# A linear-attention and ternary-FFN layer on eight cores: the order of projections, logarithms and a decay product

## The chip, the cores and the metric

One Trainium2 chip, eight cores, one batch element each (a sequence of 4096 tokens of 1024 channels). No core needs another. The metric is device time in microseconds of the slowest core. A core has a matmul engine (TensorE; PE in the profile, its weight loads PEld), VectorE (DVE), ScalarE (ACT), GpSimd (POOL) and SyncE (SP, which only issues DMAs here). Each engine runs its own instruction list in order; semaphores order them against one another.

## The reference

x is normalized (layernorm without scale), and the output is x + attention(xn) + ffn(xn).

The attention has 16 heads of 64. With q, k, v = xn W_q, xn W_k, xn W_v and gates aK = sigmoid(xn Wg_K + 3), aC = sigmoid(xn Wg_C + 3), a recurrence over the tokens keeps three 64x64 states per head:

```
C'  = aC[:, None] * C;            kC = k @ C'
G   = aK[:, None] * G  + outer(k, kC)
S   = outer(aK, aK) * S + outer(k, k)
C   = C' + outer(q, v)
out = q @ (S @ C - G)             # then @ W_o
```

The FFN is gelu(xn T(W1)^T + b1) T(W2)^T + b2, where T rounds a weight, divided by the mean magnitude of its matrix, to -1, 0 or 1.

## The kernel before

**Chunks.** The recurrence is computed in 32 chunks of 128 tokens (`CH = 32`). Gates enter as logarithms: for a chunk, e_scr = exp(-(xn Wg + b)) and sp = ln(1 + e_scr) (the softplus, L819) give minus the log of the sigmoid; a matmul with a triangular matrix ("cum") sums it over the tokens, and exponentials of plus and minus that sum (EA, IAKp for K's gates, ERKn, IRZ for C's) scale q and k on VectorE. `of_k(c)` makes Kp (in IAKp) and X (in Xs) from them, `of_c(c)` makes Z, PR and Kn. IAKp and IRZ are then transposed by DMA into Kt and Zt.

**Steps and gaps.** TensorE's list for a chunk (L721 to L726) is eight steps: A, B, C, D (`step_a` to `step_d`) for the first eight heads (g = 0), then the same for the other eight (g = 1). The steps depend on one another through masks and products on VectorE, so between them stand "gaps", filled with dense units for a later chunk that `gap_units(c, CH)` lists by hand:

- `("g", n, 0 or 1, h)`: half h of the K or C gate projection of chunk n (one bias matmul and eight of 512 columns)
- `("cum", n, 0 or 1, h)`: half of the running sum, four matmuls
- `("q", i, u)` and `("k", i, u)`: a quarter of Q or K for the pair i of chunks (16 matmuls of 256 columns)
- `("v", n, h)`: half of V, eight matmuls; `("wo", n, h)`: half of the output projection
- `("col", n)`: one matmul that spreads the decay of a whole chunk over the columns; GpSimd prepares its operand R_sb (L497)
- `("f1", f)`: FFN units in the last two chunks

Even and odd chunks have different gaps. In an odd chunk c the gates of chunk c+1 come in gap 2 (K's, two halves) and gap 3 (C's first half, cum 0 of K, C's second half, cum 1 of K), V and C's sums in gaps 4 and 5, and half of the output projection with "col" in gap 6.

**Two banks.** All dense units write two PSUM banks in turn, pD[0] and pD[1]. Unit i waits until unit i-2 was read (L516 to L521): by ScalarE's eviction (semaphore s_ev), or, for "col", by VectorE's `decay` product (s_ss).

**ScalarE** evicts the units in TensorE's order (`evict`), evicts Wn after step C and attn after step D, runs `softplus` as a pass over 1024 columns, and the rstd of the next norms. In the chunk loop (L866 to L886) the softplus of a gate is kept in `late` and run at the next step, behind that step's Wn or attn eviction (L870 to L876); ahead of it stand this step's weight operation and rstd.

**Weight operations.** W1 and W2 pass through in 128 steps spread over the chunks by `tern_slots`: first 64 sums of magnitudes (`sums`, ScalarE, L832), from about 590 us on the rounding (`to_int` on VectorE L1000, `from_int` on ScalarE L839, `clip` L1006), then a store. In odd chunks they stand at steps 1, 2, 3, 5 and 7. Their tiles (wstage) are loaded by SyncE.

**VectorE** (L1064 to L1087) runs each step's products, then norms, `of_k`, `of_c` and `decay` of the next chunk, then its weight operation. `step_d` adds and scales the three states (L983 to L995); in an odd chunk `decay(c + 1)` stands behind it at step 7.

**The start.** GpSimd issues the six projection weights in the order wgk, wgc, wq, wk, wv, wo, 4 MB each in HBM, converted to bf16 on the way (L488). TensorE runs `first_units`: transposes of xn for chunks 0 and 1, gates and sums of chunk 0, Q and K of pair 0, V of chunk 0, col. Only then chunk 0's step A begins. Gap 0 and gap 1 of chunk 0 hold the gates of chunk 1. Step B reads Kt (L635), step C's second half V (L663), step D's end Zt (L699). SyncE issues in order: the first x, constants, biases; then it waits for wk (L360), loads x of chunks 2 and 3, and after s_Kp and s_Z transposes Kt and Zt of chunk 0 (L363, L364), then the first weight tiles and the store of xn.

**The FFN** follows the chunks (`tensor_b`) and is TensorE's alone, with weights that DMA transposes bring in during the last chunks.

## Time and profile before

| | |
|---|---|
| median of 3 runs | 2037.98 us (2034.76 to 2236.71) |
| profiled execution | 2036.05 us, span of its slowest core (core 0) 2034.5 us |
| spans of the 8 cores | 2017.2 to 2034.5 us |
| TensorE matmuls / weight loads | 1908.0 us (94%) / 1233.7 us (61%) of the span |
| VectorE / ScalarE / GpSimd | 810.9 (40%) / 887.2 (44%) / 42.8 us (2%) |
| chain that ended last | PE 77%, ACT 6%, DMA 6%, issue 4%, DVE 3% of the span |

The profile is of one execution on the slowest core. "Busy" is the share in which an engine worked; on TensorE the ends of matmuls are modelled, so 94% busy is not 94% of peak. The chain is followed back from the last instruction to what released each one. The attention part lasts to about 1160 us, the FFN from there to the end.

### The profile page before, as it was taken

What the parts mean: (1) busy time and instruction counts of PE and PEld (TensorE: products, weight loads), DVE (VectorE), ACT (ScalarE), POOL (GpSimd) and SP (SyncE); (2) the same over time, 40 slices, a digit from 0 to 9 for tenths busy, and PEclk for the clock granted to TensorE, in tenths of its full rate; (3) what the DMA queues carried; (4) which work ended last, traced back from release to release, by engine and by line L of the source; (5) the groups of instructions that cost most, each with busy time, mean ns of one, the idle gap of its engine ahead of it and who ended that gap; (6) DMA issues with size and microseconds to landing.
All of it is one profiled execution on the core that took longest, in us unless ns stands there. A gap on an engine that the chain in (4) does not pass through costs nothing.

```text
span 2034.5 us, 45862 instructions; the slowest of 8 cores (2017.2 to 2034.5 us)
## 1 busy us (share of the span) xinstructions
PE 1908.0 (94%) x18096; PEld 1233.7 (61%) x18096; DVE 810.9 (40%) x1435; ACT 887.2 (44%) x1672; POOL 42.8 (2%) x43
## 2 busy tenths in 40 slices
PE   3789999999999999988999999999999999999999
PEld 1456556665666456645665766666666666666664
DVE  1255556565567676766675321111111101111110
ACT  3255666566555656565655332222222222222220
POOL 1000000000000000000000000000000000000000
PEclk8889999999999999999999999999999999999999
DMA  9944455344544665565548961111211121111111
GB/s 166 192 128 137 121 141 138 110 124 136 151 121 136 171 188 146 137 171 147 141 114 143 165 177 54 51 63 63 63 63 63 63 63 37 48 63 53 53 53 42
DMA packets 227847, 223.41 MB, mean 110 GB/s; under 512 B 172564, under 2 KB 172724, under 8 KB 227640
## 3 DMA queue, kind: packets, MB, share of 16 engines
q1 hardware_dynamic: 221256, 207.38, 38.3%
q0 software_dynamic: 6384, 13.11, 4.1%
q8 instruction: 150, 2.46, 0.5%
q14 instruction: 57, 0.47, 0.1%
HBM read 142.33 MB, written 49.28 MB: 94 GB/s over the span
## 4 chain that ended last, share of the span: by engine, by line
PE 77%; ACT 6%; DMA 6%; issue 4%; SPq 3%; DVE 3%; another core or an unknown queue 0%; ACTq 0%; POOL 0%; DVEq 0%; POOLq 0%
PE pD L562 12%; PE pD L758 11%; PE pB L740 10%; PE pU L740 10%; PE pD L543 9%; PE pS L758 5%; PE pT L758 5%; PE pD L593 4%; DMA wstage<-w 2%; DMA wq_sb<-wq 2%; SPq L267 2%; PE pD L558 1%; ACT spC L819 1%; PE pD L571 1%; ACT wstage L832 1%
## 5 line engine op out<-in xcount | busy, mean ns | idle before, releaser
L898 ACT ACTIVATE h_fm<-pU,b_sb 128x256 bf16<-128x256 f32 x240 | 113.7, 474 | 482.2 <-PE pU L740 482.2
L740 PE MATMUL pU<-xn_fm,W1T 128*128 128x256 bf16 x1920 | 229.8, 273 | 3.1 <-ACT h_fm L898 3.1
L740 PE MATMUL pB<-xn_fm,W1T 128*128 128x256 bf16 x1920 | 230.3, 273 | 0.0
L740 PEld LDWEIGHTS pU<-xn_fm,W1T 128*128 128x128 bf16 x1920 | 188.1, 98 | 28.4 <-issue 3.4
L740 PEld LDWEIGHTS pB<-xn_fm,W1T 128*128 128x128 bf16 x1920 | 188.4, 98 | 22.4
L898 ACT ACTIVATE h_fm<-pB,b_sb 128x256 bf16<-128x256 f32 x240 | 113.7, 474 | 96.1 <-PE pB L740 96.1
L800 ACT ACTIVATE e_scr<-pD 128x512 f32<-128x512 f32 x128 | 76.3, 597 | 153.0 <-PE pD L562 151.6
L1113 DVE TENSOR_TENSOR outB_sb<-pT,xB_sb 128x512 f32<-128x512 f32 x16 | 11.1, 691 | 320.9 <-PE pT L758 320.9
L562 PE MATMUL pD<-wv_sb,xn_fm 128*128 128x512 bf16 x512 | 122.5, 383 | 13.5 <-ACT V_tm L794 6.7
L562 PE MATMUL pD<-wgc_sb,xn_fm 128*128 128x512 bf16 x512 | 132.2, 405 | 0.0
L952 DVE TENSOR_TENSOR M_sb<-pU,consts_s 128x512 bf16<-128x512 f32 x128 | 82.4, 685 | 117.1 <-PE pU L651 117.1
L543 PE MATMUL pD<-xn_fm,wq_sb 128*128 128x256 bf16 x1024 | 123.0, 278 | 6.2 <-DMA wq_sb<-wq 3.7
L593 PE MATMUL pD<-wo_sb,attn 128*128 128x512 bf16 x512 | 118.3, 379 | 6.4 <-ACT V_tm L794 5.9
L543 PE MATMUL pD<-xn_fm,wk_sb 128*128 128x256 bf16 x1024 | 119.5, 276 | 4.2 <-DMA wk_sb<-wk 4.2
L562 PE MATMUL pD<-wgk_sb,xn_fm 128*128 128x512 bf16 x512 | 122.2, 382 | 0.0
L758 PE MATMUL pD<-W2Ta,h_fm 128*128 128x512 bf16 x512 | 115.7, 379 | 0.0
L543 PEld LDWEIGHTS pD<-xn_fm,wq_sb 128*128 128x128 bf16 x1024 | 98.6, 99 | 21.4 <-issue 8.4
L543 PEld LDWEIGHTS pD<-xn_fm,wk_sb 128*128 128x128 bf16 x1024 | 98.8, 99 | 19.6 <-issue 4.4
L952 DVE TENSOR_TENSOR U_sb<-pU,consts_s 128x512 bf16<-128x512 f32 x128 | 82.0, 681 | 62.2 <-PE pU L606 61.2
L1113 DVE TENSOR_TENSOR outB_sb<-pD,xB_sb 128x512 f32<-128x512 f32 x32 | 22.1, 692 | 198.9 <-PE pD L758 198.9
L1094 DVE TENSOR_TENSOR xB_sb<-xB_sb,yp_sb 128x1024 f32<-128x1024 f32 x32 | 39.1, 1222 | 130.6 <-DMA yp_sb<-ypart 130.5
L562 PEld LDWEIGHTS pD<-wgc_sb,xn_fm 128*128 128x128 bf16 x512 | 52.5, 103 | 62.4 <-issue 13.2
(137 smaller groups left out, 2943.8 us busy)
## 6 DMA issues: line engine op xcount, KB each, us to landing
wstage<-w SPq DMA_DIRECT2D x128, 512.0 KB, 4.9
x_sb<-x SPq DMA_DIRECT2D x32, 512.0 KB, 4.5
xB_sb<-x SPq DMA_DIRECT2D x32, 512.0 KB, 5.8
y<-outB_sb SPq DMA_DIRECT2D x32, 512.0 KB, 3.0
ypart<-out_sb SPq DMA_DIRECT2D x32, 256.0 KB, 3.9
w1scr<-wout SPq DMA_DIRECT2D x32, 256.0 KB, 5.2
w2scr<-wout SPq DMA_DIRECT2D x32, 256.0 KB, 5.0
yp_sb<-ypart SPq DMA_DIRECT2D x32, 256.0 KB, 5.4
```

The costliest lines, as they stand in the source:

```text
L267: e.dma_start(w2_piece(f, 0, D), dw2s[:, 128 * f:128 * (f + 1)], transpose=True).then_inc(q_w2t, 16)
L543: mm = e.matmul(out[:, 256 * b:256 * (b + 1)], w[:, D * k + 128 * j:D * k + 128 * (j + 1)], xn_fm[cc % 2][:, 256 * k:256 * (k + 1)], start ...
L558: e.matmul(out[:, :], sel[u[2]], bias[:, 512 * h:512 * (h + 1)], start=True, stop=False, skip_group_check=True)
L562: mm = e.matmul(out[:, :], xn_fm[(cc // 2) % 2][:, at:at + 128], W[n][:, D * k + 512 * h:D * k + 512 * (h + 1)], start=(kind == "v" and k ...
L593: mm = e.matmul(out[:, :], attn[cc % 2][:, 128 * k:128 * (k + 1)], W["wo"][:, D * k + 512 * h:D * k + 512 * (h + 1)], start=(k == 0), stop ...
L740: mm = e.matmul(f1_banks[fc % 4][:, 0:256], w1_piece(fc, k), xn_fm[t % 2][:, 256 * k:256 * (k + 1)], start=(k == 0), stop=(k == 7), skip_g ...
L758: mm = e.matmul(f2_banks[r][:, :], h_fm[p % 2][:, at:at + 128], w2_piece(fc, 512 * (r % 2), 512), start=(fc == 0), stop=(fc == 31), skip_g ...
L800: e.activation(e_scr[:, 512 * h:512 * (h + 1)], src[:, :], AF.Exp, scale=-1.0).then_inc(s_ev, 1)
L898: e.activation(h_fm[p % 2][:, 256 * fc:256 * (fc + 1)], f1_banks[fc % 4][:, 0:256], AF.Gelu, bias=b1_sb[:, fc:fc + 1]).then_inc(s_h, 1)
L952: return e.tensor_tensor(four(dst, 128), four(src[:, :], 128), mask[:, None, :].to_broadcast([128, 4, 128]), ALU.mult)
L1094: e.tensor_tensor(xc, xc, yp_sb[:, (m % 2) * D:(m % 2 + 1) * D], ALU.add).then_inc(s_half, 1)
L1113: e.tensor_tensor(outB[:, (m % 2) * D + at:(m % 2) * D + at + 512], f2_banks[r][:, :], xB[:, (m % 4) * D + at:(m % 4) * D + at + 512], ALU ...
```

## The change

Four edits:

- V of chunk 0 leaves the units ahead of the loop and stands at the end of chunk 0's gap 1.
- K's weight is loaded ahead of Q's, and K of pair 0 is projected ahead of Q. SyncE waits for wq where it waited for wk, that is still for the fourth weight. `of_k` gets a wait for Q's last eviction between its first and second product.
- In the chunk loop `softplus` runs directly behind the gate's second exponential, except at steps 1 and 5 (`s % 4 == 1`), where it stays late. Even chunks have their K gates at step 0 and C gates at step 1, odd chunks at steps 2 and 3.
- In odd chunks `decay(c + 1)` stands ahead of `step_d` of step 7 on VectorE.

```diff
--- before.py
+++ after.py
@@ -39,6 +39,9 @@
         gaps = [k[0:2], k[2:4], gk, [gc[0], cum[0][0], gc[1], cum[0][1]], [v[0], cum[1][0]],
                 [v[1], cum[1][1]], wo[0:1] + col, wo[1:2]]
 
+    if c == 0:
+        gaps[1] = gaps[1] + [("v", 0, 0), ("v", 0, 1)]
+
     def there(u):
         if u[0] in ("q", "k"):
             return u[1] < CH // 2
@@ -60,8 +63,8 @@
     out = [("tp", cc, h) for cc in range(2) for h in range(2)]
     out += [("g", 0, 0, 0), ("g", 0, 0, 1), ("cum", 0, 0, 0), ("cum", 0, 0, 1)]
     out += [("g", 0, 1, 0), ("g", 0, 1, 1), ("cum", 0, 1, 0), ("cum", 0, 1, 1)]
-    out += [("q", 0, u) for u in range(4)] + [("k", 0, u) for u in range(4)]
-    return out + [("v", 0, 0), ("v", 0, 1), ("col", 0)]
+    out += [("k", 0, u) for u in range(4)] + [("q", 0, u) for u in range(4)]
+    return out + [("col", 0)]
 
 
 class Dense:
@@ -109,7 +112,7 @@
     dxn = nc.dram_tensor("xnpart", [NT * 128, 2 * D], BF16, kind="Internal")
     dw1s = nc.dram_tensor("w1scr", [FF, D], BF16, kind="Internal")
     dw2s = nc.dram_tensor("w2scr", [D, FF], BF16, kind="Internal")
-    wnames = ["wgk", "wgc", "wq", "wk", "wv", "wo"]
+    wnames = ["wgk", "wgc", "wk", "wq", "wv", "wo"]
     dws = {n: nc.dram_tensor(n, [D, D], F32, kind="ExternalInput") for n in wnames}
     dw1 = nc.dram_tensor("w1", [FF, D], F32, kind="ExternalInput")
     db1 = nc.dram_tensor("b1", [FF], F32, kind="ExternalInput")
@@ -357,7 +360,7 @@
                     e.dma_start(wstage[0][at:at + 1, :], dbgk.ap()[None, :]).then_inc(q_bg, 16)
                     e.dma_start(wstage[0][at + 1:at + 2, :], dbgc.ap()[None, :]).then_inc(q_bg, 16)
                 e.dma_start(b1_st[:, :], db1.ap().rearrange("(c p) -> c p", p=128)).then_inc(q_b1, 16)
-                e.wait_ge(q_w["wk"], 16)
+                e.wait_ge(q_w["wq"], 16)
                 load_x(2)
                 load_x(3)
                 turn_kp(0)
@@ -877,7 +880,10 @@
                         for u in gaps[s]:
                             evict(u)
                             if u[0] == "g" and u[3] == 1:
-                                late = u
+                                if s % 4 == 1:
+                                    late = u
+                                else:
+                                    softplus(u)
                         if tern_at.get((c, s), 64) < 64:
                             sums(tern_at[(c, s)])
                         elif tern_at.get((c, s), 64) > 64:
@@ -924,6 +930,7 @@
                     e.wait_ge(s_ev, max(dense.ev[("cum", c, 0, 1)], dense.ev[("k", c // 2, 3)]))
                     e.tensor_tensor(four(IAKp[w][:, :], 128), of_chunk(K_fm, c), four(IAKp[w][:, :], 128),
                                     ALU.mult).then_inc(s_Kp, 1)
+                    e.wait_ge(s_ev, dense.ev[("q", c // 2, 3)])
                     e.tensor_tensor(four(Xs[w][:, :], 128), of_chunk(Q_fm, c), four(EA[:, :], 128),
                                     ALU.mult).then_inc(s_X, 1)
                     e.tensor_copy(EAst[w][:, :], last(EA)).then_inc(s_eaL, 1)
@@ -1065,6 +1072,8 @@
                     nxt = c + 1 < CH
                     ln = first_ln(c, CH)
                     for s in range(8):
+                        if c % 2 == 1 and s == 7 and nxt:
+                            decay(c + 1)
                         (step_a, step_b, step_c, step_d)[s % 4](c, s // 4)
                         if ln is not None and s in (0, 2):
                             stats(ln + s // 2)
@@ -1082,8 +1091,6 @@
                                 of_k(c + 1)
                             elif s == 6 and nxt:
                                 of_c(c + 1)
-                            elif s == 7 and nxt:
-                                decay(c + 1)
                         tern(c, s)
 
             def vector_b(e):
```

## Rows read from the trace of the kernel before

**Rows 1.** stretches: length, busy us by engine, granted clock, DMA share, GB/s
```profile
300.00:400.00 100.00, 95.14 (x1181) 62.73 (x1181) 59.97 (x112) 60.87 (x119) 3.56 (x3) 1.00 0.47 127
...
1300.00:2034.00 734.00, 730.61 (x4942) 483.28 (x4940) 96.47 (x104) 187.08 (x395) 0.00 (x0) 1.00 0.17 55
```

**Rows 2.** list of TensorE waits: total us, times, longest us
```profile
PE pD L571 <- ACT spK L819: 25.4, 15, 3.8
PE pD L571 <- ACT spC L819: 16.6, 15, 2.1
...
PE pD L558 <- DVE SS L947: 9.2, 15, 0.7
```

**Rows 3.** timeline, core 0, 60 to 98 us: start, duration, instruction, [idle, releaser]
```profile
61.31 0.93 SPq L300 DMA_DIRECT2D x_sb<-x  x2
61.43 9.51 PE L543 MATMUL pD<-xn_fm,wk_sb 128*128 128x256 bf16 x64 [4.19 <-DMA wk_sb<-wk]
...
72.50 1.63 SPq L321 DMA_TRANSPOSE Kt<-IAKp  x1
...
77.02 5.04 PE L562 MATMUL pD<-wv_sb,xn_fm 128*128 128x512 bf16 x16 [6.09 <-DMA wv_sb<-wv]
...
90.60 0.64 PE L640 MATMUL pT<-U_sb,Kt 128*64 128x128 bf16 x8 [3.31 <-DMA Kt<-IAKp]
...
96.56 0.40 PE L651 MATMUL pU<-F_sb,IRZ 64*128 64x128 bf16 x8
```

**Rows 4.** timeline, core 2, 60 to 98 us
```profile
68.61 1.46 SPq L321 DMA_TRANSPOSE Kt<-IAKp  x1
...
88.97 0.41 PE L640 MATMUL pT<-U_sb,Kt 128*64 128x128 bf16 x8 [0.55 <-DMA Kt<-IAKp]
```

**Rows 5.** DMA queues, 76 to 86 us: packets, MB, share of engines
```profile
q0 software_dynamic: 787, 1.61, 99.0%
q1 hardware_dynamic: 674, 0.17, 13.4%
```

**Rows 6.** DMA issues, 62 to 73 us: KB each, us to landing
```profile
x_sb<-x SPq DMA_DIRECT2D x1, 512.0 KB, 11.6
```

**Rows 7.** timeline, gaps 3 and 4 of an odd chunk, 336 to 347 us
```profile
337.66 0.60 ACT L800 ACTIVATE e_scr<-pD 128x512 f32<-128x512 f32 x1
...
338.41 0.38 PE L558 MATMUL pD<-bias,consts_s 128*128 128x512 bf16 x1 [0.31 <-ACT e_scr L800]
...
341.58 0.60 ACT L809 ACTIVATE IAKp<-pD 128x512 bf16<-128x512 f32 x1
...
343.09 1.16 ACT L819 ACTIVATE spC<-e_scr,cbias 128x1024 bf16<-128x1024 f32 x1
...
344.13 0.61 ACT L794 ACTIVATE V_tm<-pD 128x512 bf16<-128x512 f32 x1
...
345.39 1.90 PE L562 MATMUL pD<-wv_sb,xn_fm 128*128 128x512 bf16 x8
...
346.18 0.68 DVE L925 TENSOR_TENSOR IAKp<-K_fm,IAKp 128x1024 bf16<-128x1024 bf16 x1
```

**Rows 8.** timeline, gap 3 of two later odd chunks
```profile
736.22 1.15 ACT L839 ACTIVATE wout<-wstage,cbias 128x1024 bf16<-128x1024 f32 x1 [1.24 <-DVE wstage L1000]
...
947.27 0.58 PE L571 MATMUL pD<-consts_s,spK 128*128 128x128 bf16 x4 [3.84 <-ACT spK L819]
```

**Rows 9.** timeline, VectorE at step 7 of an odd chunk
```profile
753.78 0.42 DVE L983 TENSOR_TENSOR sumst<-pB,SCG 128x256 f32<-128x256 f32 x1 [0.18 <-PE pS L711]
```

**Rows 10.** engine times by stretch, as rows 1, around two stalls
```profile
602.00:609.00 7.00, 6.08 (x34) 2.96 (x35) 1.55 (x4) 3.75 (x7) 0.00 (x0) 0.51 0.75 217
...
739.50:746.30 6.80, 5.26 (x43) 2.64 (x44) 2.82 (x5) 5.54 (x9) 1.06 (x1) 1.00 0.82 231
```

**Rows 11.** list of cores: span, mean granted TensorE clock
```profile
core 0: 2034.5 us, clock 0.983
...
core 5: 2017.2 us, clock 0.991
```

## Prediction

> **What bounds the kernel.** I read the stretches of the span first, then TensorE's list of waits, then the instructions around each wait that the change touches. Between 300 and 400 us TensorE works 95.14 us of 100, and from 1300 to 2034 us, in the FFN, 730.61 of 734 [rows 1]. So the change can only give back what TensorE idles in the attention part, up to about 1120 us, plus what a half-speed clock costs after a stall. The list of waits names the holes it aims at: 25.4 us for the logarithm of K's gates (spK), 16.6 us for that of C's (spC), 9.2 us for the decay product (SS), 15 times each [rows 2]. Together 51 us, 2.5% of the run, is the most these edits could remove; most of it is not removable, as the next parts show.
>
> **Decay ahead of the state update** (odd chunks, step 7). The first gate matmul of the next chunk writes the bank that decay(c+1) reads. That product now stands before five state products instead of behind them. Its input, the "col" matmul, comes ahead of TensorE's whole step 7, so it finds its data ready and the wait goes: -9.2 us [rows 2]. What it displaces: the state update starts up to 0.69 us later. VectorE idles only 0.18 us ahead of it in the later chunks [rows 9], so some 0.4 us of delay shows there, but the total work up to the next U_sb is the same, and TensorE reads the state only in the second step of the next chunk. Cost 0.
>
> **spK's logarithm directly behind its exponentials.** In odd chunks it stood behind the weight operation of step 2 and the attention eviction of step 3. What is late next: the second C-gate group waits for the first one's exponential, because the two pD banks alternate. Where ScalarE has no idle time in between, putting the logarithm first only reorders a full queue: the exponential still starts at 337.66 and that group's bias matmul at 338.41 [rows 7], gain 0. Where ScalarE idles, waiting for a weight tile, the logarithm moves into the hole. Seven odd chunks are of that kind, between 139 and 947 us; the last of them is the longest stall, 3.84 us, and the smallest hole of ScalarE in the seven is 1.24 us, above the logarithm's 1.16 [rows 7, 8]. So 7 x 1.15 = -8.0 us. The rest of each stall (the exponential behind the weight operation) stays. The next norm's rstd also moves 1.15 us back; its reader on VectorE stands behind five state products and the transposed xn is wanted a chunk later: 0.
>
> **spC's logarithm, step 3 of odd chunks.** It now precedes the two exponentials of cum(0,1) and the weight operation. Before: logarithm at 343.09, V's eviction 344.13 to 344.74, the second V group at 345.39 because the cumulative matmuls and step B stand between [rows 7]. After, cum(1,0) no longer waits for it, but ScalarE's total is unchanged, V's eviction still ends at 344.74, and the second V group needs its bank. A release takes 0.15 us (338.26 to 338.41 [rows 7]), so it starts at 344.89: 0.5 us earlier, not 1.16. 14 odd chunks have a weight operation there (the last has none): -7.0 us. A new wait on V_tm of about 0.5 us should appear. K's decay exponentials end 1.16 us later; VectorE wants them 4.0 us after they end (342.18 to 346.18 [rows 7]), so that is hidden.
>
> **The start: K first, V inside chunk 0.** wk and wq are equal in size, so the fourth weight still lands just before 61.3. K's product is through long before that, but SyncE still waits for the fourth weight and issues the two x loads from 61.31 to 62.24 [rows 3], so the transpose Kt goes out at 62.3 instead of 72.50. It does not land 10 us earlier. On core 2 it was issued 3.9 us earlier than on core 0 and its reader started only 1.6 us earlier [rows 3, 4]; and between 76 and 86 us the transposes sent 674 packets of some 250 bytes beside 787 weight packets of 2 KB [rows 5]. At 67 to 73 packets a microsecond the 256 KB need 14 us as long as weights load. The x loads are ahead of it in the same queue and take until about 73 (11.6 us from issue for the second [rows 6]). I take a landing that lets step B start near 88.1 instead of 90.60: -2.5.
> The Trainium skill (DMA: Bandwidth & Descriptors, section "Queues, rings and completion order") says that an engine takes the queues with work in turns, packet by packet, and consumes a ring in order. By this rule Kt waits for the x loads and then shares with the weights, as I take it; the packet counts agree with the turns.
> Against that stands V: its 16 matmuls ran from 77.02 to 82.06, ahead of the Kt wait, which covered them. Now they stand behind it, in gap 1, at two groups of some 1.8 us [rows 3, 7]: +3.6. TensorE will idle from about 80 to 88 us, so it may run longer at half speed behind the wait than now, when it idled 3.31 us there; one group of eight more at half speed costs another 1.8, and I take half, +0.9. Start together +2.0 us: **a loss**. Bounds: if step B starts 18.1 us after Kt's issue as in [rows 3], that is at 80.4, -10.2 + 3.6 = -6.6; if it lands no earlier, +3.6 and 1.8 of clock, +5.4. I take a value near the second because core 2's row is the nearest.
> Wait instructions added (Q's eviction, 32 on VectorE) are met long before, since cum(c,0) is evicted after Q of its pair: 0. Zt, the first weight tiles and the xn store queue on SyncE behind Kt; they come no later, 0.
>
> **Clock.** Stalls drop the granted clock. Around one of the seven spK stalls, from 602 to 609 us, it was 0.51, the level of 1.2 GHz; behind another, from 739.5 to 746.3, it stayed at 1.00 [rows 10]. Over the run core 0 was granted 0.983 and core 5 0.991, and the spans differ by 17.3 us [rows 11]; 0.008 of 2034 us is 16 us of full-speed time. The seven stalls shorten by 1.15 us and are cut in two by cum(0,0). I take a third of the 16 back: -5.
> The Trainium skill (TensorE: Matmul & The Clock Gate, section "Why this matters for your kernels") asks to avoid idle gaps between matmul bursts, since the clock halves after them; it speaks against the long idle that the start gets, and for the shorter stalls behind it. Rows 10 agree on the direction in one stall of two.
>
> **End of the attention part.** Weight transposes for the FFN start when late attention units are through and have their own length; part of the gain of the last pair may come back as a wait: +0.5.
>
> Sum: -9.2 - 8.0 - 7.0 + 2.0 - 5 + 0.5 = -26.7 us. The profiled execution took 2036.05 us, so 2009.4; the median shown is 1.9 us above it, and I forecast **2010 us**, 1.4% faster.
>
> **Rivals.**
> A, renaming only. The two logarithms free nothing, as ScalarE's queue is full wherever it matters and each wait moves to the next reader: the 15.0 us stay, 2025 us. For: the first-half pairs, where exactly that happens for spK. Against: the hole of [rows 8].
> B, the clock recovers wholly: 16 instead of 5, 1999 us. For: one of the two stalls in [rows 10] left the clock alone. Against: the longest still measures 3.84 - 1.15 = 2.7 us.
> C, Kt lands in its uncontended order, its reader 18.1 us after issue: -6.6 instead of +2.0, 2001 us. Against: core 2.
> D, slower. spC's logarithm ahead of cum(0,1)'s exponentials makes IAKp late, then VectorE's product, then the transposes and the next chunk's step A. It decides once the 1.16 us exceed the 4.0 us of slack [rows 7]. If there were none: 15 x 1.16 = +17.4, and the 15.0 us of both logarithms not gained: 2010 + 32.4 = 2042 us, 0.2% slower.
>
> **Chances.** Forecast 0.62, A 0.14, B 0.11, C 0.08, D 0.03, B and C together (1990) 0.02. A measurement of this kernel tells about 2% (41 us; faster means below 1997) from no change. Faster needs B and C together, or B and a little more: 0.07. Slower by over 2% has no mechanism with such a price: 0.01. The range reaches to B and C below and A above: 1999 to 2025.
>
> **What would show it.** The SS wait gone from TensorE's list. spC's wait near 0.2 us each, with a V_tm wait of 0.5 us in its place. spK's wait near 0 but e_scr's up to 1.5 to 3 us in six chunks. One long Kt wait of 7 to 8 us near 88, step C of chunk 0 at 98.5 instead of 96.56 [rows 3]. Fewer half-clock stretches after 130 us. The forecast is wrong if step C starts before 94, if the V_tm wait is absent, or if the step from one pair to the next shrinks by less than 1 us.

## The result and the profile after

The changed kernel took 2009.53 us, the median of 4 runs (2006.2 to 2014.3), against 2034.76 for the kernel before in the same comparison: the ratio is 0.9875, with a 95% interval of 0.985 to 0.990. Some executions of this program are slowed by a lower clock on one die or on both, and every time, ratio and mean given here is of executions that were not. The forecast was 2010 us in a range of 1999 to 2025. It held, but its terms missed in opposite directions, as is shown below.

The list of cores of the kernel after (span, mean granted TensorE clock) stands against [rows 11], where core 0 had 2034.5 us at 0.983 and core 5 had 2017.2 at 0.991:

```profile
core 0: 2002.1 us, clock 0.991
...
core 4: 2004.7 us, clock 0.990
core 5: 1996.3 us, clock 0.992
```

Every core is faster, core 0 by 32.4 us and core 5 by 20.9. The slowest core is now core 4, and its 2004.7 us are 29.8 less than core 0's before. Between the fastest and the slowest core lay 17.3 us before and lie 11.0 now, but that is of these two executions: over 31 executions of the kernel before the distance is 16.6 us on the mean, over the 4 of the kernel after 14.8.

TensorE's waits after the change, core 1 (engine, line, what was waited for: total us, times, longest):

```profile
PE pD L561 <- ACT e_scr L803: 18.4, 15, 2.9
...
PE pD L565 <- ACT V_tm L797: 10.8, 28, 0.5
...
PE pT L643 <- DMA Kt<-IAKp: 6.6, 1, 6.6
PE pD L574 <- ACT IAKp L812: 6.5, 14, 0.5
...
PE pD L574 <- ACT spK L822: 2.1, 1, 2.1
PE pD L574 <- ACT spC L822: 2.1, 1, 2.1
```

and of the kernel before, the same core (what is L561 after is L558 there, three lines less):

```profile
PE pD L571 <- ACT spK L819: 19.7, 15, 3.1
PE pD L571 <- ACT spC L819: 18.3, 15, 2.1
PE pD L558 <- DVE SS L947: 9.2, 15, 0.7
PE pD L562 <- ACT V_tm L794: 6.7, 15, 0.5
...
PE pD L558 <- ACT e_scr L800: 5.0, 15, 0.7
```

Three things are to be seen. The wait for the decay product SS, 9.2 us, is gone. The waits for the two logarithms are down to one of 2.1 us each, the one at the start, but most of what they held came back under other names: spK's 19.7 and e_scr's 5.0 became e_scr's 18.4 and 2.1, and spC's 18.3 became 2.1, 6.5 for IAKp and 4.1 more for V_tm (10.8 less 6.7). And there is a new single wait of 6.6 us for Kt.

How spC's wait was divided is seen in gaps 3 and 4 of an odd chunk, core 1 of the kernel after (start, duration, instruction, [idle, releaser]):

```profile
333.77 1.15 ACT L822 ACTIVATE spC<-e_scr,cbias 128x1024 bf16<-128x1024 f32 x1
...
335.30 0.59 ACT L812 ACTIVATE IAKp<-pD 128x512 bf16<-128x512 f32 x1
335.78 1.06 ACT L835 ACTIVATE wstage<-wstage 128x1024 f32<-128x1024 f32 x1
...
336.14 0.38 PE L574 MATMUL pD<-consts_s,spC 128*128 128x128 bf16 x4 [0.43 <-ACT IAKp L812]
...
336.82 0.59 ACT L797 ACTIVATE V_tm<-pD 128x512 bf16<-128x512 f32 x1
...
337.56 1.89 PE L565 MATMUL pD<-wv_sb,xn_fm 128*128 128x512 bf16 x8 [0.35 <-ACT V_tm L797]
```

Against [rows 7] the logarithm stands ahead of the two exponentials of a sum (EA, at 334.82, and IAKp) and of the weight operation, so spC is long ready when TensorE wants it. What TensorE waits for instead is the bank: 0.43 us until the second exponential has read it, then 0.35 us for V's eviction, which still stands behind the weight operation. One wait of 1.16 us (18.3 less 2.1, by 14) became two of 0.78 together.

The start, core 0 of the kernel after, against [rows 3]:

```profile
61.15 1.49 SPq L324 DMA_TRANSPOSE Kt<-IAKp  x1
...
85.98 0.64 PE L643 MATMUL pT<-U_sb,Kt 128*64 128x128 bf16 x8 [8.38 <-DMA Kt<-IAKp]
...
97.70 0.40 PE L654 MATMUL pU<-F_sb,IRZ 64*128 64x128 bf16 x8
```

Kt was issued 11.4 us earlier than before and its reader started 4.6 us earlier. Yet step C began 1.1 us later, since V stands between the two now. Before, Kt's reader started 18.1 us after the issue; now it is 24.8.

### The profile page after: what moved, and what is told of

Its sections match the earlier page's. It is cut to its first block, busy times and chain, and to the rows that moved or that the text cites. A ratio compares the mean times of both kernels' runs of the same rounds, so it can differ in the third digit from the quotient of the medians.

```text
span 2004.7 us, 45718 instructions; the slowest of 8 cores (1993.7 to 2004.7 us)
## 1 busy us (share of the span) xinstructions
PE 1875.6 (94%) x17920; PEld 1230.7 (61%) x18096; DVE 810.4 (40%) x1435; ACT 885.1 (44%) x1672; POOL 42.5 (2%) x43
## 4 chain that ended last, share of the span: by engine, by line
PE 76%; DMA 5%; issue 4%; ACT 4%; SPq 4%; another core or an unknown queue 3%; DVE 2%; ACTq 0%; DVEq 0%
PE pD L565 13%; PE pD L761 11%; PE pB L743 10%; PE pU L743 10%; PE pD L546 8%; PE pS L761 5%; PE pT L761 5%; PE pD L596 5%; DMA wstage<-w 2%; SPq L270 2%; ACT e_scr L803 1%; DMA Kt<-IAKp 1%; ACT V_tm L797 1%; PE pD L574 1%
## 5 line engine op out<-in xcount | busy, mean ns | idle before, releaser
L743 PEld LDWEIGHTS pB<-xn_fm,W1T 128*128 128x128 bf16 x1920 | 187.9, 98 | 21.7
L565 PE MATMUL pD<-wv_sb,xn_fm 128*128 128x512 bf16 x465 | 113.0, 379 | 19.6 <-ACT V_tm L797 16.7
```

The source lines that it names most:

```text
L565: mm = e.matmul(out[:, :], xn_fm[(cc // 2) % 2][:, at:at + 128], W[n][:, D * k + 512 * h:D * k + 512 * (h + 1)], start=(kind == "v" and k ...
L743: mm = e.matmul(f1_banks[fc % 4][:, 0:256], w1_piece(fc, k), xn_fm[t % 2][:, 256 * k:256 * (k + 1)], start=(k == 0), stop=(k == 7), skip_g ...
```

## The experiments

Ten kernels were run, nine of them with five rounds beside the kernel before. To see where in the run a difference arises, the table gives, for the profiled execution of each, means over the eight cores: when VectorE's first mask operation of step C in chunk 0 started, and its first mask operation at all (that of step A) in chunks 4, 18 and 28; the span; and the clock time missing behind 130 us. That last figure is worked out from the records of the granted clock: each stretch's length times one minus its granted clock. It counts idle time in such stretches too, so it is an estimate of what the clock costs, and some 0.8 us of each figure is a last stretch that reaches past the span's end. The column behind the span is the same mean over every execution timed, with their number; it varies by 1 to 3 us from one execution to the next, so a difference of that size between two profiled executions says little.

| kernel | step C, chunk 0 | chunk 4 | chunk 18 | chunk 28 | span | span, all executions | clock missing | ratio (95%) |
|---|---|---|---|---|---|---|---|---|
| before | 95.8 | 218.9 | 684.9 | 1023.2 | 2025.5 | 2027.4 (31) | 9.8 | 1 |
| after | 97.5 | 218.1 | 672.3 | 998.1 | 1998.2 | 2000.1 (4) | 3.3 | 0.9875 (0.985 to 0.990) |
| e1 decay alone | 95.9 | 218.8 | 680.1 | 1018.1 | 2019.9 | 2018.6 (5) | 12.2 | 0.9947 (0.9932 to 0.9962) |
| e2 logarithms alone | 96.2 | 219.6 | 678.3 | 1008.1 | 2010.2 | 2009.3 (6) | 4.9 | 0.9900 (0.9884 to 0.9916) |
| e3 start alone | 97.9 | 223.2 | 688.0 | 1030.1 | 2032.3 | 2029.2 (9) | 12.9 | 1.0010 (0.9993 to 1.0026) |
| e4 V ahead again | 93.7 | 217.9 | 673.6 | 1000.9 | 2003.9 | 1999.1 (6) | 10.3 | 0.9844 (0.9826 to 0.9863) |
| e5 Kt ahead of x | 89.9 | 213.0 | 668.0 | 995.4 | 1996.6 | 1994.9 (4) | 5.5 | 0.9841 (0.9820 to 0.9862) |
| e6 spC late again | 97.3 | 218.3 | 675.6 | 1004.6 | 2003.9 | 2004.0 (3) | 3.3 | 0.9880 (0.9859 to 0.9901) |
| e7 one weight operation later | 97.3 | 216.3 | 667.9 | 993.1 | 1993.8 | 1994.8 (5) | 4.2 | 0.9845 (0.9827 to 0.9862) |
| e8 two weight operations later | 97.6 | 216.0 | 666.1 | 988.2 | 1989.5 | 1989.6 (4) | 2.7 | 0.9813 (0.9792 to 0.9835) |
| e9 = e8 and e5 | 89.3 | 209.3 | 659.5 | 981.6 | 1982.2 | 1983.6 (4) | 2.6 | 0.9777 (0.9761 to 0.9794) |
| e10 Kt ahead, V ahead | 89.4 | 211.8 | 666.1 | 992.6 | 1994.8 | 1994.8 (1) | 4.8 | one run, 2004.87 us |

Beside e1 to e4 the kernel before had 2028.2 us in that column, beside e5 to e8 2026.7.

### The three parts, one at a time

**e1, the decay product alone.** The kernel before with only this edit:

```diff
                     for s in range(8):
+                        if c % 2 == 1 and s == 7 and nxt:
+                            decay(c + 1)
                         (step_a, step_b, step_c, step_d)[s % 4](c, s // 4)
...
-                            elif s == 7 and nxt:
-                                decay(c + 1)
```

> The kernel before with only the decay product ahead of the state update in odd chunks. Theory (each wait is worth itself): TensorE's 15 waits on SS go, 9.2 us, so about 2027 us and a ratio of 0.9955 to the kernel before; the waits on spK, spC and e_scr stay as they were (25, 17 and 4 us). Rival (the stall moves on): the next late thing, the state update now starting up to 0.7 us later, shows as a wait of steps A or B on the state, and the gain is under 4 us, ratio above 0.998.

Measured: 2027.44 us, ratio 0.9947. The mean span fell by 5.6 us in the profiled execution and by 9.6 over all. The SS wait of 9.2 us is not in TensorE's list. The missing clock time grew from 9.8 to 12.2 us, and 0.2 us more were missing between 98 and 130 us, which takes 2.6 of the profiled gain away; without it the edit is worth 8.2 us. In the pairs without a long stall, chunks 6 to 14, the step from one pair to the next is 64.6 us on the mean of the cores where it was 65.4: 0.78 less, somewhat more than the wait of 0.61. The stages show where the clock took it back: seven pairs from chunk 4 to 18 took 4.7 us less, but the five from 18 to 28 only 0.3 less, and in those 1.9 us more of clock were missing (690 to 1030 us: 4.3 before, 6.2 here).

**e2, the two logarithms alone.** The kernel before with:

```diff
                             if u[0] == "g" and u[3] == 1:
-                                late = u
+                                if s % 4 == 1:
+                                    late = u
+                                else:
+                                    softplus(u)
```

> The kernel before with only the logarithms run directly behind the exponentials (except steps 1 and 5). Theory: 0.5 us in each of 14 odd chunks from spC and 1.15 us in each of the seven with a long spK stall, 15 us, and some 5 us of clock on the slowest core: 2016 us, ratio 0.990; TensorE's wait on spC turns into waits on IAKp (0.4 us each) and V_tm (0.5 us each), spK's into e_scr's. Rival (renaming only): no time moves, ratio 0.998 to 1.0. Rival (clock): ratio 0.987 or lower, with no half-clock stretch behind 130 us on any core.

Measured: 2019.07 us, ratio 0.990; mean span -15.3 us. But 4.9 us of these are clock (9.8 to 4.9), with 0.6 the other way between 98 and 130 us. What the logarithms free by themselves is 11.0 us, against 15.0 in the sum. The step between pairs without a long stall is 65.1 us against 65.4, so spC's part is 0.3 us a pair. The rivals are out: the time moved, and clock time is still missing.

**e3, the start alone.** The kernel before with K's weight and K first, the wait for wq, the wait inside `of_k`, and V in gap 1:

```diff
+    if c == 0:
+        gaps[1] = gaps[1] + [("v", 0, 0), ("v", 0, 1)]
...
-    out += [("q", 0, u) for u in range(4)] + [("k", 0, u) for u in range(4)]
-    return out + [("v", 0, 0), ("v", 0, 1), ("col", 0)]
+    out += [("k", 0, u) for u in range(4)] + [("q", 0, u) for u in range(4)]
+    return out + [("col", 0)]
...
-    wnames = ["wgk", "wgc", "wq", "wk", "wv", "wo"]
+    wnames = ["wgk", "wgc", "wk", "wq", "wv", "wo"]
```

> The kernel before with only the start edits: wk ahead of wq, K ahead of Q, V of chunk 0 in gap 1. Theory (the start is a loss): step B of chunk 0 waits 8 us for Kt until about 86, V behind it costs 3.6 us, and step C of chunk 0 comes 1 to 2 us later than before (mean over the cores 97.5 against 95.8); the run is 1 to 2 us slower, ratio 1.000 to 1.001. Rival (V inside the chunk gains): step C before 94 and a ratio of 0.997.

Measured: 2039.25 us, ratio 1.0010. Step C comes at 97.9 instead of 95.8: the start alone loses, 2.1 us on the mean. The profiled spans are 6.8 us longer on the mean, 3.1 of which are clock missing behind 130 us and 1.1 between 98 and 130. The interval of the ratio, -1.4 to +5.3 us, holds the loss at the start, and does not exclude zero. Over all executions the mean span is 1.0 us longer.

Together the three alone give -10.8, -20.4 and +2.0 us by their ratios, -29.2 in sum; the whole change measured 25.5 (0.0125 of 2037), with about 5 us of interval on either side. The parts add up within what can be told.

### Inside the start: V's place and Kt's place

**e4.** The kernel after, V back ahead of step A:

```diff
-    if c == 0:
-        gaps[1] = gaps[1] + [("v", 0, 0), ("v", 0, 1)]
...
-    return out + [("col", 0)]
+    return out + [("v", 0, 0), ("v", 0, 1), ("col", 0)]
```

> The changed kernel with V of chunk 0 back ahead of chunk 0's step A; K's weight stays first. Theory: V fills TensorE from 77 to 82 us while Kt is under way, which lands near 86 as in the changed kernel, and the gate groups of gap 0 end at about 87, so step B hardly waits; step C of chunk 0 at about 92.5 instead of 97.5, the run 4 to 5 us faster than the changed kernel: 2005 us, ratio 0.985. Rival (V was not what the start lost): step C stays above 96 and the ratio at 0.9875.

Measured: 2007.18 us, ratio 0.9844. Step C comes 3.8 us earlier than in the kernel after, though step A comes 10.8 us later (84.1 instead of 73.3). The reason is in the two timelines, here core 4 of this experiment

```profile
77.45 4.81 PE L562 MATMUL pD<-wv_sb,xn_fm 128*128 128x512 bf16 x15 [6.70 <-DMA wv_sb<-wv]
...
87.42 0.41 PE L640 MATMUL pT<-U_sb,Kt 128*64 128x128 bf16 x8
...
91.98 0.40 PE L651 MATMUL pU<-F_sb,IRZ 64*128 64x128 bf16 x8
```

and core 4 of the kernel after

```profile
85.79 0.64 PE L643 MATMUL pT<-U_sb,Kt 128*64 128x128 bf16 x8 [8.49 <-DMA Kt<-IAKp]
...
86.76 3.62 PE L565 MATMUL pD<-wgc_sb,xn_fm 128*128 128x512 bf16 x8 [0.33 <-issue]
...
93.74 3.61 PE L565 MATMUL pD<-wv_sb,xn_fm 128*128 128x512 bf16 x16 [0.72 <-ACT e_scr L803]
...
97.29 0.40 PE L654 MATMUL pU<-F_sb,IRZ 64*128 64x128 bf16 x8
```

Ahead of step A V's matmuls lie in a hole that Kt's flight makes anyway; Kt's reader then has no wait at all, on any core. In gap 1 they follow the wait: 3.6 us of work, and eight matmuls of 512 columns take 3.62 us instead of 1.9, since the clock stands at the lower level after the hole, which V no longer fills. The two stretches between step B and step C show it, first the kernel after, then this experiment, both core 4 (length, busy us by engine, granted clock, DMA share, GB/s):

```profile
85.79:97.29 11.50, 10.44 (x46) 4.49 (x48) 1.41 (x2) 2.77 (x5) 0.00 (x0) 0.76 0.85 245
```

```profile
87.42:91.98 4.56, 4.56 (x34) 2.23 (x31) 1.71 (x3) 2.61 (x6) 0.00 (x0) 1.00 1.14 218
```

The kernel before, with V ahead but a wait of 2.2 us for Kt on this core, had the lower clock in its stretch too:

```profile
90.28:96.53 6.25, 6.25 (x30) 2.67 (x31) 1.41 (x2) 0.65 (x2) 0.00 (x0) 0.73 1.05 302
```

Its first eight gate matmuls took 3.58 us as well. A clock of 0.73 over 6.25 us is 1.7 us missing, 0.76 over 11.50 is 2.8: against the kernel before the lower clock costs 1.1 us more, and most of the rest is V itself and the wait of 0.72 us.

By the ratios e4 gains some 6 us on the kernel after, though their intervals overlap; over all executions its mean span is 1.0 us shorter, and 2.7 without the two in which two cores had a reduced clock (see the last section). So of the start's two moves, K first helps and V inside chunk 0 costs more than that brings.

**e5.** The kernel after, with the transpose Kt issued ahead of the wait for wq and of the two x loads:

```diff
+                turn_kp(0)
                 e.wait_ge(q_w["wq"], 16)
                 load_x(2)
                 load_x(3)
-                turn_kp(0)
```

> The changed kernel with SyncE's transpose Kt of chunk 0 ahead of the wait for the fourth weight and of the two x loads. Theory (Kt is late because it queues behind the x loads and then shares the engines with the weights): issued near 58.5 us, some 14 us of shared transfer behind it, it lands before 80 us; TensorE no longer idles 8 us in step B, V inside chunk 0 costs nothing, step C of chunk 0 comes near 89 us instead of 97.5 and the run is 8 us faster than the changed kernel, ratio 0.9835 to the kernel before. Rival (the x loads are wanted too): they now land 10 us later, VectorE's statistics of chunk 2, which stand ahead of step B's product, wait for them, and step C comes at 93 or later, ratio 0.985 or above.

Measured: 2003.82 us, ratio 0.9841, step C at 89.9, that is 7.6 us earlier. DMA issues up to 66 us (KB each, us from issue to landing), core 4 of this experiment and of e4, where the x loads go first:

```profile
x_sb<-x SPq DMA_DIRECT2D x2, 512.0 KB, 23.5
Kt<-IAKp SPq DMA_TRANSPOSE x1, 20.5
```

```profile
x_sb<-x SPq DMA_DIRECT2D x2, 512.0 KB, 10.3
Kt<-IAKp SPq DMA_TRANSPOSE x1, 24.7
```

Put first, Kt lands 4.2 us sooner after its issue, and the x loads pay with 13 us that nobody misses. That is the queue's order at work; the prediction had taken it from the Trainium skill (DMA: Bandwidth & Descriptors, "Queues, rings and completion order"), and the exchange agrees. But order alone does not make the transpose fast: even first it needs 20 us here. This and an issue 3.4 us earlier on the mean of the cores took the Kt wait away:

```profile
80.41 0.41 PE L643 MATMUL pT<-U_sb,Kt 128*64 128x128 bf16 x8
```

(core 1 of e5; no idle time stands behind it). 5.1 of the 7.6 us are left at chunk 4 and 1.6 in the mean span, 2.2 of the difference being missing clock. How the gain shrinks from chunk 4 to the end of this execution I can't place; over all executions the mean span is 5.2 us below the kernel after. The ratios put the gain at 7 us, but each carries 4 to 5 us of interval and they overlap.

**e10, both.** Kt ahead of the x loads and V ahead of step A: the diffs of e4 and e5 together.

> The changed kernel with Kt's transpose ahead of the x loads and V of chunk 0 back ahead of step A. Theory (V inside the chunk pays only when Kt is early): TensorE waits for V's weight until 77 us and runs V, step A and the gates until about 87; step C of chunk 0 at about 92 us on the mean over the cores, 2 us later than e5_kt_ahead (89.9), where with a late Kt it was 4 us earlier (93.7 against 97.5). Rival (V's place is worth the same whatever Kt does): step C at 86.

Measured, in one run: 2004.87 us, step C at 89.4. This expectation missed: 92 was wrong by 2.6 us. Core 4 of this experiment:

```profile
72.47 6.36 PE L562 MATMUL pD<-wv_sb,xn_fm 128*128 128x512 bf16 x16 [5.95 <-DMA wv_sb<-wv]
...
83.98 0.41 PE L640 MATMUL pT<-U_sb,Kt 128*64 128x128 bf16 x8
...
88.54 0.40 PE L651 MATMUL pU<-F_sb,IRZ 64*128 64x128 bf16 x8
```

V started at 72.47 where e4 had 77.45, on the mean of the cores 73.5 against 77.2. V waits for its weight, and that weight landed earlier although nothing of its own issue was changed: the x loads, 1 MB, land 22 us after their issue here and 10.3 in e4, so they take less of the traffic while wv is loading. That this is why wv came earlier is argued from these landings, not tested. Where V's weight lands early, V ahead of step A costs nothing, and with Kt early V in gap 1 costs nothing either: e5 and e10 differ by 0.5 us at step C.

### Inside the logarithms

**e6, spC's alone undone.** The kernel after, with C's logarithm of odd chunks late again:

```diff
-                                if s % 4 == 1:
+                                if s % 4 in (1, 3):
```

> The changed kernel with C's logarithm of odd chunks late again (behind cum(0,1)'s exponentials and the weight operation of step 3), all else as changed. Theory: the waits on spC come back (1.16 us in most odd chunks), those on IAKp and V_tm there go, and 7 us are lost against the changed kernel: about 2016 us, ratio 0.991. Rival (spC only renamed its wait): ratio stays at 0.9875.

Measured: 2011.23 us, ratio 0.9880, so 1 us slower than the kernel after by the ratios, with overlapping intervals. The expected 0.991 lies just above the interval: the logarithm is worth less than I said. The mean span over all executions is 3.9 us longer, that of the profiled one 5.7 at the same missing clock behind 130 us (0.9 more between 98 and 130 us). The twelve pairs from chunk 4 to 28 took 786.3 us against 780.0, 0.52 us for each, but that holds pairs with long stalls, which differ from one execution to the next. In the pairs without one, chunks 6 to 14, the step is 64.6 us against 64.3: 0.3 us, the same as in e2. The forecast had 0.5 for each. Over 14 chunks 0.3 us makes some 4.5 us instead of 7.

**e7 and e8, what the waits moved to.** If V's eviction is late because the weight operation stands ahead of it, moving that operation should free it. e7 is the kernel after with the weight operation of odd chunks' step 3 run in step 4, behind V's first eviction; e8 also moves that of step 2 behind the first eviction of step 3 (`op` runs a step's weight operation; this is e8, and e7 has `s == 4` and `s == 3`):

```diff
                         for u in gaps[s]:
                             evict(u)
+                            if held is not None and s in (3, 4):
+                                op(held)
+                                held = None
...
+                        if c % 2 == 1 and s in (2, 3):
+                            held = (c, s)
+                        else:
+                            op((c, s))
```

> The changed kernel with ScalarE's weight operation of odd step 3 moved behind V's first eviction in step 4. Theory (what is left of spC's gain is held by ScalarE's full queue, V's eviction behind the weight operation): the V_tm waits in gap 4 (0.56 us in 14 chunks) go, the IAKp waits (0.43) stay, 8 us less than the changed kernel, ratio 0.9835. Rival: the weight chain through SyncE and VectorE is delayed by it and makes longer waits elsewhere, ratio at or above 0.9875.

> As e7_op3_later, and the weight operation of odd step 2 moved behind the eviction of C's first gate group in step 3. Theory (the rest of each spK stall is the exponential behind the weight operation): TensorE's 15 waits on e_scr fall from 19 us to 0.67 us each, 9 us more gained and the half-clock stretches behind 130 us gone, ratio 0.978, about 1992 us. Rival (the stall moves on): the weight tile is as late as before, and the wait for it now stands ahead of EA, so the cumulative matmul of gap 3's end or V waits instead, ratio as e7_op3_later.

Measured: e7 2003.95 us, ratio 0.9845; e8 1997.00 us, ratio 0.9813. Both went the expected way and fell short. In e7 the mean span fell by 4.4 us (5.3 over all executions), where 8 were expected. Core 1's list has the reason (first the kernel after as shown above, 10.8 us of V_tm in 28 waits):

```profile
PE pD L561 <- ACT e_scr L803: 21.4, 15, 3.2
PE pD L565 <- ACT V_tm L797: 6.3, 14, 0.5
```

The V_tm wait of the odd chunks is gone, 4.5 us, and that is all there was to have: it was 0.32 us each, not the 0.56 that the expectation took. The waits for e_scr grew by 3.0 us on this core. e8 goes at those. The same core:

```profile
PE pD L561 <- ACT e_scr L803: 10.5, 16, 0.7
```

No e_scr wait is longer than 0.7 us now, on any core, so the long stalls of [rows 8] came from the weight operation standing ahead of the gate's exponential, as the prediction read them. The lower clock did not go with them, as the expectation had it: 2.7 us are missing, against 3.3. Core 3, the slowest of the profiled execution, has other waits in their place: W2Ta 4.2 us, and products of the same chunk, Wn_sb and M_sb:

```profile
PE pT L761 <- DMA W2Ta<-w2scr: 4.2, 1, 4.2
PE pT L695 <- ACT Wn_sb L848: 3.9, 4, 1.8
PE pT L688 <- DVE M_sb L970: 3.8, 2, 2.4
```

Held back, the weight operation now stands ahead of other evictions; that these wait where its tile is late is my reading and was not tested. The mean span fell by 8.7 us against the kernel after, the slowest core's by only 3.1. That is this execution's: over all of them the two fell by 10.5 and 11.8.

**e9, the best of them.** e8 with e5's order.

> The changed kernel with both: Kt's transpose ahead of the x loads (as e5_kt_ahead) and the two weight operations of odd chunks later on ScalarE (as e8_ops_later). Theory (the start and the odd chunks have nothing in common): the gains add, 6 us and 12 us against the changed kernel: 1991 us, ratio 0.978 to the kernel before. Rival (the weight tiles set the pace of the later pairs): what the start gains is given back as longer waits for weight tiles, ratio 0.981 as e8_ops_later alone.

Measured: 1990.57 us, ratio 0.9777 (0.9761 to 0.9794), as expected: the only kernel here that beats the one before by over 2%, and 1.0% faster than the change as it was made (0.9777 by 0.9875). The mean span is 16.5 us below the kernel after over all executions, and e5 and e8 alone had 5.2 and 10.5: the gains add. In the profiled one it is 16.0, of which 8.8 are there at chunk 4. Its clock listing has cores 2 and 7 at 0.995, the highest of the profiled executions.

## Why the prediction held, and where it did not

**The sum against the runs.** The forecast named a step from pair to pair at least 1 us shorter: in the pairs without a long stall it went from 65.4 us to 64.3. On the mean of the cores the change brought 27.3 us. (The sum's 2009.4 and the 1.9 us of the median above it would make 2011.3, not the 2010 that was put down; and that median, 2037.98, is of three times of which one, 2236.71, was slowed.) Of the -26.7 in the sum, these were the terms and what answers to them:

| term | forecast | measured |
|---|---|---|
| decay ahead of the state | -9.2 | SS wait gone, 9.2; -8.2 net of the clock, 0.78 a pair (e1) |
| spK's logarithm | -8.0 | -5.9 in waits |
| spC's logarithm | -7.0 | -4.7 in waits, 0.3 a pair in e2 and e6 |
| start | +2.0 | +1.7 at step C (e3 +2.1) |
| clock | -5 | -6.5 on the mean of the cores |
| end of attention | +0.5 | none seen |

The waits, the start and the clock come to 24.6 of the 27.3 us. What makes the other 2.7 is not shown. If the decay product is worth its 0.78 us in all 15 pairs, that would be 2.5 of it, which is an estimate.

**Decay.** The mechanism and size held. The state update paid nothing that can be seen, and no new SS wait appeared elsewhere.

**spK's logarithm: the step that was mis-sized.** The forecast was that spK's wait would vanish, that e_scr's would stay at 1.5 to 3 us in six chunks, and that each of seven stalls would shorten by 1.15. Names and places were right. The size was not: the waits for spK and e_scr together, on the mean of the cores, fell from 26.3 to 20.4 us, 5.9 instead of 8.0. The seven long stalls of core 0 summed to 20.2 us before and 14.2 after, but singly they went by anything: one of 3.20 us became one of 4.12. Core 0 before, the stall and the load of its weight tile (us from issue to landing):

```profile
602.81 0.58 PE L571 MATMUL pD<-consts_s,spK 128*128 128x128 bf16 x4 [3.20 <-ACT spK L819]
```

```profile
wstage<-w SPq DMA_DIRECT2D x1, 512.0 KB, 6.6
```

and core 0 of the kernel after, the same chunk:

```profile
589.92 0.39 PE L574 MATMUL pD<-consts_s,spK 128*128 128x128 bf16 x4
...
590.78 0.75 DVE L1007 TENSOR_SCALAR wstage<-wstage,colst 128x1024 f32<-128x1024 f32 x1 [5.37 <-DMA wstage<-w]
591.68 1.15 ACT L842 ACTIVATE wout<-wstage,cbias 128x1024 bf16<-128x1024 f32 x1 [3.22 <-DVE wstage L1007]
...
593.69 0.59 ACT L803 ACTIVATE e_scr<-pD 128x512 f32<-128x512 f32 x1
...
594.42 0.59 PE L561 MATMUL pD<-bias,consts_s 128*128 128x512 bf16 x1 [4.12 <-ACT e_scr L803]
```

```profile
wstage<-w SPq DMA_DIRECT2D x1, 512.0 KB, 8.3
```

SyncE issued the tile's load at 591.89 us before and at 582.41 after, so the load comes earlier with the kernel, and TensorE reached the place 7.72 and 7.89 us behind that issue, nearly the same. The stall grew because this load took 8.3 us instead of 6.6. What the edit itself does is seen from the landing on. Before, the stall ended 4.29 us behind the tile's landing (the median of the 49 stalls over 1 us that come after 590 us, all cores); after, it ends 3.75 us behind it (38 such stalls), since the chain on ScalarE now ends with the gate's exponential of 0.59 us where it ended with the logarithm of 1.15. And TensorE arrives 0.2 us later against the issue (7.71 and 7.94), since the cumulative matmuls, 0.39 us, now stand ahead of the stall. Together the wait of a stall shortens by 0.77 us if the load takes as long as before, and seven times 0.77 is 5.4, near the measured 5.9. The prediction took off the whole length of the pass that left, and not its difference to the pass that ends the stall now. In time a stall gives some 0.3 us more, which no list of waits shows: the cumulative matmuls ran behind the stall, 0.58 us of them at the lower clock, and run ahead of it now in 0.39. On core 0 the next bias matmul started 4.98 us behind the landing before (603.50) and starts 3.74 behind it now. So part of what is missing from this term comes back as clock.

**spC's logarithm.** Forecast: spC's wait at 0.2 us and a V_tm wait of 0.5 in its place. Measured: IAKp 0.43 and V_tm 0.32 to 0.35. The logarithm displaced the two exponentials by its whole length, and TensorE's sums wait for the second of them to free the bank; I had priced only the eviction behind it. What is left is 0.4 us a chunk by these waits (4.7 us in all on the mean of the cores) and 0.3 by the steps of e2 and e6, against 0.5. Rival D, that the later IAKp reaches VectorE and the transposes, is out: no such wait is in the list, and e6, which undoes that order, was no faster.

**The start.** The loss was right, and its two halves missed in opposite directions. On core 0 Kt's reader came at 85.98 where 88.1 was forecast, 2.1 us better; its wait was 8.38 us, and 4.2 to 8.5 by core, where 7 to 8 was forecast. Between it and step C lay 11.7 us against 6.0 before, +5.8 where +4.5 was forecast. On core 0 V itself took 3.6 us, as forecast. C's gates and their sum took 1.5 us more than before where 0.9 were put down: their first half 3.62 us instead of 2.90 and their second 2.42 instead of 1.89, against the 1.9 us that eight such matmuls take at 2.4 GHz. And ahead of V TensorE waited 0.72 us for the eviction of the gates' half, which the sum did not have. Rival C, Kt in 18.1 us, is out with 24.8. The reason given for it stands: e5 shows the x loads' share of the delay, 4 to 5 us, and the rest is there with the transpose first in the queue.

**The clock: the other mis-sized term.** I took a third of core 0's 16 us, 5. On the mean of the cores 6.5 us came back (missing clock 9.8 to 3.3). In the two profiled executions core 0 alone got back 13.7 of 17.5, and comparing slowest core with slowest core (17.5 missing on core 0, 5.4 on core 4) 12.1 of the 29.8 us are clock and 17.7 are shorter waits, where the sum had 5 and 21.7. But core 0's 17.5 was that execution's: over the 31 executions of the kernel before every one of the eight cores was the slowest at least twice, core 0 in three of them, and each has a mean clock of 0.987 or 0.988. Over all executions the mean clock rose from 0.9874 to 0.9906 and that of each execution's slowest core from 0.9852 to 0.9888, which is 6.4 and 7.2 us of full-speed time. So rival B, the clock recovering nearly wholly, came true on one core of one execution and not as a rule; the term was 1.5 to 2 us too small. That the total stayed at the forecast is partly luck: the logarithms gave some 4 us less than their 15.0 (e2), the clock 1.5 to 2 more than its term, and the 2.7 us that no term has did the rest. e2 has the clock's gain by itself (4.9 missing) and e1 has not (12.2): it comes with the logarithms' shorter stalls. The long stall still halves the clock where it comes; core 0 of the kernel after, around the one of 4.12 us and around one of 2.50:

```profile
594.00:601.00 7.00, 6.58 (x34) 2.97 (x35) 2.79 (x6) 3.65 (x7) 0.00 (x0) 0.54 0.73 212
857.00:864.00 7.00, 5.83 (x57) 3.02 (x57) 3.91 (x8) 5.54 (x10) 1.05 (x1) 1.00 0.72 191
```

The first is at 1.2 GHz for nearly all of it, the second at 2.4 throughout. This is the direction that the Trainium skill gives (TensorE: Matmul & The Clock Gate, "Why this matters for your kernels"), and the price of the gaps was somewhat larger than I let it be.

**Rival A,** that the waits are only renamed, holds in part. The five groups shown of core 1 before sum to 58.9 us, the five after (without Kt) to 39.9: 19.0 are gone, 9.2 of them with SS, and the others bear new names.

## What to carry to other kernels

Where a pass is moved ahead in an engine's list, look for what it displaces (here two exponentials that free a bank), and price a stall by the pass that will end it afterwards: the wait shortens by the difference between the two, not by the length of the one that left. Work that hides a late transfer should stay ahead of that transfer's reader: moved behind, it costs its own length, and the hole that it no longer fills brings the lower clock. Read the clock over several executions before pricing it, since the core that loses most is another one each time.

## What the hardware showed that was not expected

A DMA transpose of 256 KB took seven times as long at the start, while another queue was loading weights, as in the steady part of the same kernel. Rows of the DMA issues of the kernel after, core 4, from 60 to 76 us and then from 300 to 400 us:

```profile
Kt<-IAKp SPq DMA_TRANSPOSE x1, 24.7
```

```profile
Kt<-IAKp SPq DMA_TRANSPOSE x3, 3.4
```

In e4, cores 2 and 3 were granted a clock that is neither 1.00 nor 0.50, for over 100 us, while core 4 had 1.00. Core 2, from 130 to 180 us (the next 50 us have 0.81 too, and core 3 the same):

```profile
130.00:180.00 50.00, 47.83 (x460) 24.84 (x464) 26.35 (x50) 30.93 (x59) 2.11 (x2) 0.81 0.49 133
```

Both cores lost some 15 us by chunk 4 against the others (231.1 and 230.3 against 213 to 216). 22.7 and 23.1 us of clock are missing on them and 3.1 to 10.9 on the other six. The Trainium skill (TensorE: Matmul & The Clock Gate, "Seeing it yourself") tells of a third clock of 13/16 that a limiter gives a whole die; the value agrees, 0.81, but here it held for two cores of the four, and through the FFN all eight cores stood at 1.00 in every profiled execution; the measurement decides. Of the other executions of e3 and e4 three show the same in their mean clocks, always on two neighbouring cores: cores 2 and 3 at 0.974 and 0.979, and at 0.973 and 0.975, cores 0 and 1 at 0.976 and 0.977, beside 0.984 and more on the rest. Why is open. It is most of why e4's mean span lies above the kernel after though its start is faster.
